# An attention, recurrence and expert kernel: the next unit's layer norm among the masks, and a last list of 128-row tiles

### What is the reference?

```python
x = x + _L0_attn_ref(_layernorm(x), ...)   # softmax attention, 16 heads of 8, gated
x = x + _L0_ffn_ref(_layernorm(x), ...)    # c = f*c + i*g over the batches; h = tanh(x @ wo.T + c_final @ uo.T + bo)
x = x + _L1_attn_ref(_layernorm(x), ...)   # causal linear attention in chunks, 8 heads, RMS norm, projection
x = x + _L1_ffn_ref(_layernorm(x), ...)    # each token goes to 2 of 8 experts: gelu(x @ W1) @ W2, weighted by its gates
```

### Which lines change?

1. In the second layer, `h`, `hT` and `ln2` of unit n+1 move into unit n: the matmul of `h` that needs no recurrence state becomes a job of its own, `hx`, ahead of the masks `A10.1` and `A11.1`, `h` follows it, and `hT` and `ln2` come right after those masks, ahead of the routing (`pos`, `rows`) and of `O0.1` to `on1.1`. ScalarE's half of the norm is a job `ln2a`, at the unit's start. For unit 0, `hx` also comes before the recurrence, and `proj` of the other half goes behind the norm.
2. The last two softmax passes take the side table `LATE_PASS` with slots of their own for gates, tanh and output transposes; the last pass transposes `x1` before its last values and leaves `oT3` to the list.
3. GpSimd's zeros for the second layer wait for slot 18 of the last pass.
4. The experts' third list ends at tile 24; a fourth has 21 tiles of 128 rows, so there are 46 tiles, where there were 39. Transposes, matmuls, gelu, outputs and scatters of those tiles take 128 rows; each still loads its expert's whole weights.

```diff
-LATE_OUT = {"oT1": (22,), "oT2": (26,)}
+LATE_PASS = {"i": (19, 20, 21, 23), "g": (26, 28, 29, 30), "oT1": (22,), "oT2": (25,)}
+LATE_TANH = (19, 24, 31)
+ZEROS_AT = 18
-EARLY = (27, 28)
+EARLY = (26, 27)
...
-NTL = 2 * NT * P // MT + E - 1
+HALF = MT // 2
...
-LISTS = ((0, full_tiles(2)), (full_tiles(2), full_tiles(3)), (full_tiles(3), NTL))
-FIRST = tuple(first for first, _ in LISTS)
+FULL = full_tiles(4)
+NTL = FULL + (2 * NT * P - FULL * MT) // HALF + E - 1
+LISTS = ((0, full_tiles(2)), (full_tiles(2), full_tiles(3)), (full_tiles(3), FULL), (FULL, NTL))
+ALL_PLACED = 2
+FIRST = tuple(first for first, _ in LISTS[:ALL_PLACED + 1])
+
+
+def rows_of(i):
+    return MT if i < FULL else HALF
...
-    put(0, "fig_f", "fig_i", "fig_g")
+    put(0, "fig_f", "oT3", "fig_i", "fig_g", "hx.0", "hx.1")
     put(1, "attT")
-    put(0, "recur")
-    put(1, "proj")
-    put(0, "h.0", "h.1", "hT.0", "hT.1")
+    put(0, "recur", "h.0", "h.1", "hT.0", "hT.1")
     for n in range(len(UNITS)):
         o, last = n - 1, n == len(UNITS) - 1
-        put(n, "ln2")
         if n == 0:
-            put(1, "x1n")
+            put(n, "ln2", "ln2a")
+            put(1, "proj", "x1n")
+        else:
+            put(n, "ln2a")
         put(n, "x2T.0", "x2T.1", *per_half(0, *FRONT1[1:]))
...
+        put(n + 1, "hx.0", "hx.1", "h.0", "h.1")
         put(n, "A10.1", "A11.1")
-        put(n + 1, "h.0", "h.1")
+        put(n + 1, "hT.0", "hT.1", "ln2")
         put(o, "pos")
...
-        put(n, "O0.1")
-        put(n + 1, "hT.0", "hT.1")
-        put(n, "O1.1", "on0.1", "on1.1")
+        put(n, "O0.1", "O1.1", "on0.1", "on1.1")
...
     for i in range(10, NTL):
+        if i == FIRST[-1]:
+            order.append(("list", 3, None))
         fetch(i)
         tile(i)
...
+                pool.wait_ge(probs_used, SLOTS * (2 * B - 1) + ZEROS_AT)
                 pool.wait_ge(gate_exp, 2 * B)
...
                     if early:
+                        last[0].x1_transpose()
                         values(it, SLOTS - 1)
-                        last[0].x1_transpose()
-                        side("oT3", 0)
...
-                        mm = pe.matmul(ps[:, k, (f % 2) * MT:(f % 2 + 1) * MT], up_of(i, f), xgT[:, i % 2], start=True, stop=True)
+                        mm = pe.matmul(ps[:, k, (f % 2) * MT:(f % 2) * MT + rows_of(i)], up_of(i, f), xgT[:, i % 2, 0:rows_of(i)], start=True, stop=True)
```

More of the change, by code:

```diff
@@ L72, in side_jobs @@
 def side_jobs(has_front, has_att, has_post):
-    times = AT if has_front else AT | LATE_OUT
+    times = AT if has_front else AT | LATE_PASS
     jobs = ["xT", "m0", "m1", "m2", "m3", "q", "k"] * has_front + ["attT", "wo", "x1T", "f", "i", "g"] * has_post
@@ L80, in side_parts @@
 def side_parts(jobs, slot):
-    times = AT if "xT" in jobs else AT | LATE_OUT
+    times = AT if "xT" in jobs else AT | LATE_PASS
     return [(job, part) for job in jobs for part, at in enumerate(times[job]) if at == slot]
@@ L126, in full_tiles, with placed_upto @@
     return rows // MT - (E * (MT - 1) // MT)
-LISTS = ((0, full_tiles(2)), (full_tiles(2), full_tiles(3)), (full_tiles(3), NTL))
-FIRST = tuple(first for first, _ in LISTS)
+FULL = full_tiles(4)
[5 more added lines that the diff above has]
+    return MT if i < FULL else HALF
+def placed_upto(i):
+    return sum(16 * rows_of(j) // P for j in range(i % RESULTS, i, RESULTS))
 FRONT1 = ("x2T", "qf0", "qf1", "kf0", "kf1", "v", "kt0", "kt1")
@@ L235 @@
 ORDER = unit_order()
-ALONE = ("list", "rows", "home", "out", "ln2", "ln3", "ln3n", "rms", "rms2", "top2", "top2n", "recur", "x1n")
+ALONE = ("list", "rows", "home", "out", "ln2", "ln2a", "hx", "oT3", "ln3", "ln3n", "rms", "rms2", "top2", "top2n", "recur", "x1n")
 class Banks:
@@ L382, in build @@
                     turns = itertools.cycle((0, 1, 4))
-                flush = u == LISTS[-1][0]
+                flush = u == FIRST[-1]
                 turned = [u] * (u in FIRST) + [u + 1] * (u + 1 < NTL and u + 1 not in FIRST)
@@ L386, in build @@
                 late += down * flush
-                late += [(f"xT.{i}", 6 + i % 2 if i >= LISTS[-1][0] else 7) for i in turned]
+                late += [(f"xT.{i}", 6 + i % 2 if i >= FIRST[-1] else 7) for i in turned]
                 late += [(f"up0.{u}", 2 * (u % 2)), (f"up2.{u}", 2 * (u % 2) + 1)]
@@ L712, in _ @@
                         if i == first:
-                            sp.wait_ge(rows_placed, 16 * 2 * UT * (n + 2))
+                            sp.wait_ge(rows_placed, 16 * 2 * UT * min(n + 2, len(UNITS)))
                         row = sp.value_load(todo[0:1, 0, i:i + 1], min_val=0, max_val=XROWS - MT)
@@ L717, in _ @@
                             sp.wait_ge(homes, i - XG + 1)
-                        sp.dma_start(xg[s], xrows[bass.ds(row, MT), :].rearrange("(t p) c -> p t c", p=P)).then_inc(xg_loaded[s], 16)
+                        sp.dma_start(xg[s][:, 0:rows_of(i) // P], xrows[bass.ds(row, rows_of(i)), :].rearrange("(t p) c -> p t c", p=P)).then_inc(xg_loaded[s], 16)
                 for s in range(RESULTS):
-                    sp.wait_ge(y_placed[s], 32 * len(range(s, NTL, RESULTS)))
+                    sp.wait_ge(y_placed[s], sum(16 * rows_of(i) // P for i in range(s, NTL, RESULTS)))
                 for b in range(B):
@@ L811, in place_results @@
                     wait_free(pool, f"dn.{i}")
-                    for t in range(MT // P):
+                    for t in range(rows_of(i) // P):
                         pool.indirect_dma_start(yrows[:], bass.IndirectOffsetOnAxis(ap=home_int[:, s, t:t + 1], axis=0),
@@ L1067, in body @@
                                 last[0].norm1()
+                                last[0].x1_copy()
                             else:
@@ L1073, in body @@
                             stages[stage]()
-                        if stage == "collect3" and early:
-                            last[0].x1_copy()
                     if has_att:
@@ L1131, in list_tiles @@
                     first, end = LISTS[n]
+                    size = rows_of(first)
                     count = end - first
@@ L1137, in list_tiles @@
                         s.did(v.memset(done[:], 0.0))
-                    s.did(v.scalar_tensor_tensor(tiles_int[:, 0], taken[:], 0.0 if n == len(LISTS) - 1 else 1.0 - MT, round_up[:], ALU.add, ALU.add))
-                    s.did(v.tensor_scalar(tiles_int[:, 1], tiles_int[:, 0], int(math.log2(MT)), None, ALU.logical_shift_right))
+                    elif size < MT:
+                        s.did(v.tensor_scalar(done[:, 0:E], done[:, 0:E], float(MT // size), None, ALU.mult))
+                    s.did(v.scalar_tensor_tensor(tiles_int[:, 0], taken[:], float(size - MT) if n == len(LISTS) - 1 else 1.0 - MT, round_up[:], ALU.add, ALU.add))
+                    s.did(v.tensor_scalar(tiles_int[:, 1], tiles_int[:, 0], int(math.log2(size)), None, ALU.logical_shift_right))
                     s.did(v.tensor_copy(avail, tiles_int[:, 1]))
-                    s.go(v.tensor_scalar(step, avail, -float(MT), float(CAP), ALU.mult, ALU.add))
+                    s.go(v.tensor_scalar(step, avail, -float(size), float(CAP), ALU.mult, ALU.add))
                     s.did(v.tensor_tensor(left, avail, done[:, 0:E], ALU.subtract))
-                    s.go(v.scalar_tensor_tensor(step, done[:, 1:E + 1], float(MT), step, ALU.mult, ALU.add))
+                    s.go(v.scalar_tensor_tensor(step, done[:, 1:E + 1], float(size), step, ALU.mult, ALU.add))
                     s.did(v.tensor_tensor(ends[:], before, left.unsqueeze(1).to_broadcast([P, E, E]), ALU.mult))
@@ L1148, in list_tiles @@
                     s.go(v.tensor_reduce(at_tile[:, 0, 0:count], was, AX_X, ALU.add))
-                    s.go(v.tensor_scalar(done_rows[:], done[:, 0:1], float(MT), None, ALU.mult))
+                    s.go(v.tensor_scalar(done_rows[:], done[:, 0:1], float(size), None, ALU.mult))
                     s.did(v.tensor_tensor(moved, was, step.unsqueeze(1).to_broadcast([P, count, E]), ALU.mult))
@@ L1152, in list_tiles @@
                     s.go(v.tensor_scalar(todo[:, 1, first:end], at_tile[:, 0, 0:count], float(E - 1), None, ALU.min))
-                    s.did(v.scalar_tensor_tensor(at_tile[:, 2, 0:count], steps_of[:, 0:count], float(MT), at_tile[:, 1, 0:count], ALU.mult, ALU.add))
+                    s.did(v.scalar_tensor_tensor(at_tile[:, 2, 0:count], steps_of[:, 0:count], float(size), at_tile[:, 1, 0:count], ALU.mult, ALU.add))
                     v.tensor_scalar(todo[:, 0, first:end], at_tile[:, 2, 0:count], done_rows[:], None, ALU.add).then_inc(todo_ready, 1)
@@ L1163, in output @@
                     k = product(f"dn.{i}")
-                    r = i % RESULTS
+                    r, T = i % RESULTS, rows_of(i) // P
                     if i >= RESULTS:
-                        v.wait_ge(y_placed[r], 32 * (i // RESULTS))
+                        v.wait_ge(y_placed[r], placed_upto(i))
                     v.wait_ge(homes, i + 1)
```

(40 more changed lines are left out.)

### What did one profiled run look like?

One profiled execution on the slowest core, in us unless ns is written; L12 is line 12 of the kernel. 1 busy time (PEld: TensorE's weight loads), 2 busy tenths in 40 slices (PEclk: granted clock), 3 DMA queues, 4 the chain that ended last, 5 costly groups with the idle time before them and its releaser, 6 DMA issues.

```text
span 1072.6 us, 19463 instructions
## 1 busy us (share of the span) xinstructions
PE 940.4 (88%) x6558; PEld 495.9 (46%) x6558; DVE 485.4 (45%) x1603; ACT 681.0 (63%) x923; POOL 167.1 (16%) x190
## 2 busy tenths in 40 slices
PE   3269999999999999999998997989898979899990
PEld 2123232333333333333332333667676768799990
DVE  5804316264263453463212317465857575622224
ACT  1058989888888888888987883433433434545550
POOL 3000000000000000000002000000333307577551
PEclk9569999999999999999999999999798979899995
DMA  6310331402302302303803300000000044578736
GB/s 159 121 55 2 99 111 59 149 2 90 121 0 88 120 0 100 108 32 108 255 26 108 100 1 0 2 1 2 19 25 18 25 159 137 167 238 252 231 120 235
DMA packets 64891, 97.78 MB, mean 91 GB/s; under 512 B 7966, under 2 KB 44581, under 8 KB 64809
## 3 DMA queue, kind: packets, MB, share of 16 engines
q1 hardware_dynamic: 59312, 86.31, 25.7%
q0 software_dynamic: 4544, 8.54, 2.3%
q10 hardware_dynamic: 960, 1.97, 0.5%
HBM read 54.05 MB, written 48.32 MB: 95 GB/s over the span
## 4 chain that ended last, share of the span: by engine, by line
PE 68%; DVE 10%; ACT 9%; issue 7%; DMA 3%; SPq 1%; ACTq 1%; DVEq 0%; POOL 0%; POOLq 0%
PE ps L1585 17%; PE ps L1571 14%; ACT prob L1344 7%; PE ps L1715 6%; PE ps L1700 6%; PE ps L1756 3%; PE ps L1791 2%; PE ps L1538 2%; PE ps L1679 2%; PE ps L1684 2%; PE ps L1535 2%; PE ps L1462 2%; PE ps L1484 2%; DVE st L1105 1%; ACT tg L1306 1%
## 5 line engine op out<-in xcount | busy, mean ns | idle before, releaser
L1344 ACT ACTIVATE prob<-ps 128x1024 f32<-128x1024 f32 x512 | 495.3, 1022 | 117.9 <-PE ps L1571 110.6
L1585 PE MATMUL ps<-prob,V_st 128*32 128x512 f32 x2048 | 276.3, 612 | 0.1
L1571 PE MATMUL ps<-QK_st 32*128 32x512 f32 x1024 | 207.0, 503 | 30.2 <-ACT prob L1344 13.9
L1571 PEld LDWEIGHTS ps<-QK_st 32*128 32x128 f32 x1024 | 79.4, 184 | 182.0 <-ACT prob L1344 143.0
L754 POOL COPY V_st<-VG 128x256 f32<-128x256 f32 (+1 forms) x16 | 6.7, 422 | 560.1 <-PE ps L1585 542.8
L813 POOL DMA_INDIRECT yrows<-prob,home_int x78 | 77.1, 989 | 43.7 <-issue 20.1
L805 POOL DMA_INDIRECT xrows<-xrow,idx x64 | 62.4, 975 | 71.5 <-DVE idx L1277 53.2
L1585 PEld LDWEIGHTS ps<-prob,V_st 128*32 128x32 f32 x2048 | 40.6, 108 | 64.3 <-issue 62.8
L1040 DVE RECIPROCAL rden<-ps 128x16 f32<-128x16 f32 x32 | 8.1, 254 | 123.6 <-PE ps L1625 123.6
L895 DVE TENSOR_TENSOR front<-ps,bqkvg 128x256 f32<-128x256 f32 x28 | 11.8, 423 | 78.5 <-PE ps L1484 73.1
L1226 DVE TENSOR_TENSOR prob<-ps,const_sb 128x512 f32<-128x512 f32 x64 | 39.7, 681 | 11.2 <-PE ps L1791 10.7
(11 more groups left out here) (315 smaller groups left out, 1313.8 us busy)
## 6 DMA issues: line engine op xcount, KB each, us to landing
xrows<-pad SPq DMA_DIRECT2D x8, 2376.0 KB, 9.5
QK_st<-packed_weights SPq DMA_DIRECT2D x21, 578.0 KB, 4.0
QK_st<-qk_rows SPq DMA_DIRECT2D x124, 96.0 KB
qk_rows<-split SPq DMA_DIRECT2D x14, 512.0 KB, 3.4
front<-packed_weights SPq DMA_DIRECT2D x12, 578.0 KB
packed_weights<-in_w SPq DMA_DIRECT2D x2, 2048.0 KB
prob<-yrows SPq DMA_DIRECT2D x8, 512.0 KB, 6.5
qk_rows<-split SPq DMA_DIRECT2D x14, 256.0 KB, 3.4
```

The costliest lines, as they stand in the source:

```text
L1344: act.activation(prob[:, n % PROBS], S[:, n % 2], ACT.Exp).then_inc(probs_ready, 1)
L1571: mm = pe.matmul(S[:, n % 2, j], K_st[rows, i, kt * P:(kt + 1) * P], Q_st[rows, i, qh * HN:(qh + 1) * HN], start=True, stop=True)
L1585: mm = pe.matmul(O[VW * j:VW * (j + 1), qh], V_st[:, i, kt, j], prob[:, (2 * slot + j // 2) % PROBS, j % 2], start=(kt == 0), stop=(kt == ...
```

### What were the times without the change?

| | |
|---|---|
| median of 3 runs | 1069.41 us (1066.09 to 1069.82) |
| profiled execution, its own time | 1074.45 us |
| its span in the trace | 1072.6 us |
| TensorE matmuls busy | 940.4 us (88%) |
| ScalarE busy | 681.0 us (63%) |
| VectorE busy | 485.4 us (45%) |
| GpSimd busy | 167.1 us (16%) |

### What happened to the run time?

The kernel now needs 0.59% less time.

The changed kernel takes 1062.81 us (median of 14 runs, 1058.12 to 1067.79), the kernel before, in the runs beside it, 1069.62 us: a ratio of 0.9941, 95% interval 0.9918 to 0.9965. That is 6.8 us faster, where 20 were forecast, and 0.8 us outside the range. The two profiled executions lie 13 us apart (1074.45 and 1061.19 us), because the one of before is slower than its median; so the traces are compared here stage by stage and the sums by the medians.

The account below looks back on a forecast made before the run. It took TensorE's norm waits at unit starts and its work in the last expert list as the bounds: 1069.4 - 13 - 8 = 1048 us. It expected 1049 us, range 1037 to 1062, faster with chance 0.91.

Parts of the forecast that it names:

- 8 us for this term: Last list of expert tiles, 128 rows each: gain 13 us by TensorE, 6 by transfers; 8 us taken.
- the 13 us for the layer norm of the next unit: Second layer's four unit starts: norm done beside the masks saves 8 + 3 + 2 = 13 us.
- 8 of TensorE's 12.2 us of waiting: Unit starts: of 19.2 us waiting for VectorE's norm, less 7.0 at the longest, 8 of the remaining 12.2 go.
- The matmuls behind the waits: Next eight matmuls after each unit-start wait, 4.97 us against 3.63 later: 3 us gained in all.
- The first unit: First unit's start: the matmul without the state goes ahead, the chain through the recurrence stays; 2 us gained.
- The small tiles: Last expert list: each small tile loads 578 KB at 298 GB/s, so transfers set about 2.2 us, TensorE's work 1.87.
- the reading back unchanged: Kernel's end, after the expert tiles: reading back the results takes as long as before.
- The zeros and the side table: Later GpSimd zeros and the side table of the last softmax passes: nothing measurable.

### Why was the prediction wrong, and which part held?

**The main cause of the measured gain is the list of small tiles.** With 256 rows in those tiles again and all else as changed the kernel took 1070.9 us, the same as before (ratio 1.0004, 0.9986 to 1.0022); with 128 rows it takes 1062.8 (ratio 0.9941). The forecast took 8 us for this term; it gave 8.1 by the times and 6.7 by the ratios, the whole of the 6.8 us measured.

**The step that failed is the 13 us for the layer norm of the next unit.** I took 8 of TensorE's 12.2 us of waiting at the starts of units 1 to 3, as TensorE would have "the unit's last outputs to work on meanwhile", 3 for faster matmuls behind, and 2 at the first unit. TensorE's waits at the starts did not fall by 8 us: they went from 19.2 us (all four starts) to 21.8. With the norm of units 1 to 3 put back to the unit's start the kernel took 1063.2 us, not measurably more than 1062.8, and the units were 2.1 us longer in all. Three things ate the gain, and the slower matmuls further down are a fourth:

- The norm is a serial chain on VectorE, and in the new order it stands behind the second half's masks in VectorE's queue (the norm ahead of the masks was not tried). At the start of unit 2 the masks run from 758.11, the residual `XX` from 760.51, the norm's statistics from 761.89, and the last normalised tile ends at 768.0: 7.4 us behind the masks. TensorE has work until 764.0. In VectorE's order of time in the changed kernel (start us, us):

```profile
758.11 2.48 DVE L1245 TENSOR_TENSOR prob<-ps,const_sb 128x512 f32<-128x512 f32 x4
760.51 1.28 DVE L1221 TENSOR_TENSOR XX<-ps,XX 128x512 f32<-128x512 f32 x2
761.89 1.64 DVE L1121 BATCH_NORM_STATS2 st<-XX 128x6 f32<-128x128 f32 x8
...
767.18 0.85 DVE L1142 TENSOR_SCALAR att<-XX,w 128x128 f32<-128x128 f32 x3
...
768.20 0.17 DVE L1293 TENSOR_TENSOR taken<-ps,taken 128x8 f32<-128x8 f32 x1
```

- The routing now stands behind that chain, and it holds the PSUM bank (a part of the buffer that TensorE writes its results to) that the unit's last transposes (L1849) need. They wait 4.50 us for it at the start of unit 2; ScalarE empties them before it turns to its own half of the norm (L1414), and the second half of `x2T` (L1699) waits 1.73 us for that. TensorE and then ScalarE, changed kernel:

```profile
763.35 0.66 PE L1849 MATMUL ps<-const_sb,split 128*128 128x128 f32 x4
768.51 1.09 PE L1849 MATMUL ps<-const_sb,split 128*128 128x128 f32 x4 [4.50 <-DVE taken L1293]
769.39 1.06 PE L1699 MATMUL ps<-const_sb,att 128*128 128x128 f32 x4
772.18 1.11 PE L1699 MATMUL ps<-const_sb,att 128*128 128x128 f32 x4 [1.73 <-ACT att L1414]
```

```profile
769.64 0.39 ACT L1434 ACTIVATE split<-ps 128x256 f32<-128x256 f32 x1 [4.93 <-PE ps L1849]
...
770.50 1.63 ACT L1414 ACTIVATE att<-XX,w 128x128 f32<-128x128 f32 x4
```

- At the start of unit 1, where no routing stands in the way, the two matmuls of the next unit's recurrence output, `hx` and `h`, now come before the masks' matmuls and take TensorE 3.5 us (701.96 to 705.49). VectorE, which before sat idle for 4.34 us between masks and residual, sits idle for 3.63 us ahead of the masks instead, and that unit keeps its length (50.30 us before, 50.13 after).

That VectorE's chain sets the unit starts is shown from its other end. With the three correction steps of the norm's inverse root left out, a chain shorter by some 1.8 us at four starts, the kernel took 1053.6 us, 9 us less (11 by the ratios, 0.9836 and 0.9941), and TensorE's waits at the starts fell from 21.8 to 15.4 us. With the routing put ahead of the norm the wait for the bank is gone and the kernel took 1060.8 us, which is not clear of the intervals; the wait for the norm is then 18.3 us, nearly the 19.2 of before.

**The matmuls behind the waits** were to gain 3 us, and they lost 3.4: the first eight take 5.20 to 5.78 us at the four starts, where they took 4.38 to 4.97. The clock granted to TensorE over these eight is 0.69, 0.62, 0.62 and 0.60 of full speed, where it was 0.82, 0.74, 0.72 and 0.75, means between its two levels (1.2 and 2.4 GHz); the same eight later in unit 2 take 3.63 us at 1.00. At the start of unit 2, before and after (the stretch, its length, busy times of the engines; the clock is the third figure from the end):

```profile
777.61:782.58 4.97, 4.97 (x10) 2.23 (x11) 3.23 (x11) 2.66 (x4) 3.75 (x5) 0.72 0.15 48
```

```profile
773.29:778.90 5.61, 5.61 (x11) 2.29 (x10) 2.85 (x9) 2.66 (x4) 4.39 (x5) 0.62 0.17 53
```

Ahead of them TensorE idled for 4.50 and 1.73 us here, and for 3.97 us before. At the first two starts its last idle time was shorter than before (6.13 and 3.50 us, where it was 7.02 and 3.91) and the clock lower all the same, so what lowered it there stays open. Without these eight matmuls the three units are 1.0, 0.6 and 1.4 us shorter than before: 3.0 us, of which the slower matmuls take back 2.4.

**The first unit** was to gain 2 us from the matmul that goes ahead. From the end of the last pass to the unit's start it takes 22.9 us, and 23.1 before: after `hx` TensorE waits 2.7 us for the recurrence's state, and then 6.1 us for the norm, where that wait was 7.0.

**The small tiles: right size, wrong mechanism.** I put a small tile at 2.2 us by its bytes, 578 KB of weights and its rows at 298 GB/s. It does take 2.25 us, but with half of the weights' bytes left out the time stayed (1064.3 us, ratio 0.9935, where all of them give 0.9941); that the size came out is luck. The trace shows SyncE issuing the pair of loads, weights and rows, every 2.2 us, with 1.9 us of waiting in the whole list of small tiles; TensorE alone would need 1.89 us for a tile. The step from those rows to the cause is an inference: an edit that makes the issue itself cheaper was not tried. Of the gain 2.2 us lie behind TensorE's last matmul, because the last scatters, four one after another every 1.28 us before, end sooner behind small tiles; the forecast, which held the reading back unchanged, overlooked that.

**The zeros and the side table** were forecast as nothing, and that held within the interval. With the zeros early again the kernel took 1062.8 us. The trace of before shows a VectorE copy of 3.47 us beside them, and TensorE waiting 2.99 us for it; in the trace with the zeros early again the same copy took 0.62 us. How often the long copy comes about no run shows; the times show no cost.

### What carries over to other kernels?

To move a job earlier in an order that all engines share helps only if the engine that waits gets more work, or the chain gets a shorter path from its last input; here the chain stood behind the masks on its own engine, and what was put ahead of or behind it came back as another wait. So follow the moved job to what stands last before it, its inputs and its engine's queue, and ask what each job behind it holds: a routing step that waits in a PSUM bank is a cost as soon as the bank comes round. And when tiles shrink, count what each costs the engine that issues its loads, not only bytes and matmuls.

### What did the runs show of the hardware?

- SyncE needs about 1.1 us from one issue of a tile's loads to the next when each takes its address from a value that it loads first (992.78, 993.91, 995.00, 996.15), also with 45% fewer bytes. For two per tile that is 2.2 us, above the 1.89 us of a tile's matmuls. The trace has the load of the value by itself, 0.27 us at the median; 0.15 us of register work and 0.34 us for the issue are the other long pieces. The Trainium skill, "DMA: Bandwidth & Descriptors", section "Latency and other measured facts", gives `tensor_load` a floor of about 600 ns. The trace does not agree with that figure (shortest, median and longest, in ns):

```profile
L730 SPq TENSOR_LOAD <-todo x46: 263/268/386, 862.1 to 1025.7; - x46
```

- A VectorE copy of 128x512 took 0.43 us in the changed kernel, where no memset ran beside it, and 0.62 and 3.47 us beside GpSimd's memsets. The Trainium skill, "SBUF — State Buffer", section "Who interferes with whom", says that some VectorE copies and GpSimd's operations take a common pair of ports as a lock, and that the one that comes second blocks. The traces agree: in the 3.47 us three memsets end one behind the other (at 578.76, 579.65 and 581.46 us) and the copy 0.42 us after the last, and in the 0.62 us it came in behind the one that was running. Why two further memsets went ahead of the waiting copy in the one trace and none in the other, no run shows.
